# Gathers of key rows let go twelve groups ahead instead of sixteen

## The diff under test

The wait on the values is counted in groups, from group 12 on, and reaches twelve groups back. It now holds for tile 1 too. In tile 1 the gathers of group 5 also wait for the first turn, those of groups 6 and 7 for the first and second scores.

```diff
+        AHEAD = NG + NG // 2
...
                 for q in range(FIXED // QD if i == 0 else 0, P // QD):
-                    if i >= 2 and q % (GQ // QD) == 0:
-                        pool.wait_ge(a_pv, NG * (i - 2) + q // (GQ // QD) + 1)
+                    g = q // (GQ // QD)
+                    if q % (GQ // QD) == 0:
+                        if i == 1 and g == NG - 3:
+                            pool.wait_ge(a_gt, 1)
+                        elif i == 1 and g > NG - 3:
+                            pool.wait_ge(a_s, g - (NG - 3))
+                        if NG * i + g >= AHEAD:
+                            pool.wait_ge(a_pv, NG * i + g - AHEAD + 1)
                     gather_rows(i, q)
```

## What the kernel has to compute

```python
I = jnp.einsum('bths,h->bts', s_i, idx_w)
I = jnp.where(local[None], jnp.inf, I)
I = jnp.where(causal[None], -jnp.inf, I)
_, idx = jax.lax.top_k(I, kk)
key_c = (c_kv @ W_uk)[bi, idx].reshape(B_, L_, kk, N_HEAD, D_HEAD)
value = (c_kv @ W_uv)[bi, idx].reshape(B_, L_, kk, N_HEAD, D_HEAD)
...
scores = (jnp.einsum('bhld,bhlkd->bhlk', q_c, k_c) + jnp.einsum('bhld,blkd->bhlk', q_r, key_r)) * scale
attn = jax.nn.softmax(scores.astype(jnp.float32), axis=-1).astype(v.dtype)
out = jnp.einsum('bhlk,bhlkd->bhld', attn, v)
```

## Where the time went without the edit

| | before |
|---|---|
| time, median of 3 runs | 1288.82 us (1287.14 to 1300.05) |
| profiled execution: own time, span | 1293.12 us, 1291.3 us |
| busy: PE, DVE, ACT, POOL | 1038.5, 787.5, 706.9, 583.4 us |
| mean granted TensorE clock | 0.852 |
| gathers on POOL (L796) | 496, 974 ns each, 482.9 us busy |
| POOL idle before a gather: until PE's values, until idx_T | 109.5 us (35 times), 48.2 us (3 times) |
| ACT attn_out (L1928), idle before, most of it | 216.1 us, 139.0 us until "remote" |

### One profiled run, no edit

The page is one execution under the profiler, slowest core; times in us unless marked ns, Lnnn a source line. Parts: engine busy times, 40 slices in busy tenths (PEclk is TensorE's granted clock), DMA queues, the critical chain, the costliest instruction groups (busy, mean ns, idle before and its releaser), DMA issues. The chain is left out here.

```text
span 1291.3 us, 20562 instructions
## 1 busy us (share of the span) xinstructions
PE 1038.5 (80%) x7246; PEld 785.8 (61%) x7246; DVE 787.5 (61%) x1466; ACT 706.9 (55%) x1928; POOL 583.4 (45%) x618
## 2 busy tenths in 40 slices
PE   8999999999874887777877887877786784719987
PEld 5888676676533565555656665756665663608744
DVE  5888755756554776666677575656655672603336
ACT  5776554746454657545665575465564551515645
POOL 0210343533463656556566665565565636162001
PEclk9999999999885878778787887787887785858989
DMA  7000010000053242251232221212212203021000
GB/s 218 14 18 2 1 37 1 1 1 1 26 134 92 56 116 65 52 121 33 63 75 66 60 61 32 55 41 49 59 33 57 60 17 62 10 62 42 1 1 32
DMA packets 58884, 62.18 MB, mean 48 GB/s; under 512 B 27776, under 2 KB 43296, under 8 KB 58400
## 3 DMA queue, kind: packets, MB, share of 16 engines
q1 hardware_dynamic: 42912, 36.48, 10.8%
q0 software_dynamic: 15872, 24.41, 9.0%
HBM read 52.72 MB, written 8.13 MB: 47 GB/s over the span
## 5 line engine op out<-in xcount | busy, mean ns | idle before, releaser
L796 POOL DMA_INDIRECT gathered_rows<-key_table,idx_T x496 | 482.9, 974 | 351.0 <-issue 129.5
L844 PE MATMUL bank<-gate_w 128*128 128x384 f32 x384 | 167.8, 495 | 65.3 <-DVE x L2465 27.3
L2448 DVE TENSOR_TENSOR turned_rows<-bank,rank_rope 96x512 f32<-96x512 f32 x128 | 87.6, 684 | 193.8 <-remote 107.3
L844 PEld LDWEIGHTS bank<-gate_w 128*128 128x128 f32 x384 | 85.8, 230 | 118.4 <-issue 84.1
L1928 ACT ACTIVATE attn_out<-bank 32x128 f32<-32x128 f32 x128 | 33.5, 262 | 216.1 <-remote 139.0
L2422 DVE SCALAR_TENSOR_TENSOR index_sums<-index_relu,iw,index_sums 128x512 f32<-128x512 f32 (+4 forms) x114 | 76.2, 669 | 82.8 <-ACT index_relu L1882 55.0
L844 PE MATMUL bank<-probs_window,local_values 80*32 80x128 f32 x256 | 58.6, 316 | 68.8 <-issue 44.1
L1309 PE MATMUL bank<-ident,gathered_rows 128*96 128x128 f32 x512 | 90.5, 306 | 18.4 <-DVE turned_rows L2448 10.7
L1882 ACT ACTIVATE index_relu<-bank 128x512 f32<-128x512 f32 (+4 forms) x152 | 75.1, 509 | 43.9 <-remote 21.1
L844 PE MATMUL bank<-index_k_hi,index_q 128*128 128x512 f32 (+5 forms) x160 | 81.8, 515 | 19.1 <-ACT index_relu L1882 8.7
L2458 DVE CUSTOM_DVE_ANT_0 masked_scores<-bank,score_mask 128x208 f32<-128x208 f32 x124 | 46.4, 374 | 60.3 <-issue 25.5
(11 more groups left out here) (310 smaller groups left out, 2559.5 us busy)
## 6 DMA issues: line engine op xcount, KB each, us to landing
queries_in<-q_rot SPq DMA_DIRECT2D x32, 256.0 KB
gathered_rows<-key_table,idx_T POOLq DMA_INDIRECT x496
q_rot<-rotated SPq DMA_DIRECT2D x16, 256.0 KB
queries_in<-q_lat SPq DMA_DIRECT2D x16, 256.0 KB
h<-in_h SPq DMA_DIRECT2D x2, 1024.0 KB, 8.3
q_lat<-q_latent_sb SPq DMA_DIRECT2D x8, 256.0 KB
local_values<-key_table SPq DMA_DIRECT2D x15, 80.0 KB
rope_tables<-in_cos_ql SPq DMA_DIRECT2D x4, 256.0 KB
```

The lines of the kernel that those rows point to most:

```text
L796: pool.indirect_dma_start(out=G[i % 2][:, gather_place(i, q), :], out_offset=None, in_=key_table[0:index_width(i), :], in_offset=bass.Indi ...
L844: return pe.matmul(out_, lhsT, rhs, start=start, stop=stop, **kw)
L2448: v.tensor_tensor(GT[n % 2].rearrange("r (j p) -> r j p", j=4), bank[2][0:ROW, :].rearrange("r (j p) -> r j p", j=4), rank_rope[:].unsquee ...
```

## On the chip

Faster: a run takes 2.2% less time than it did.

The changed kernel takes 1262.17 us (median of 10 runs, 1256.09 to 1271.65), the kernel before, run beside it, 1292.1 us: the ratio is 0.9778, with a 95% interval of 0.9742 to 0.9814. It is faster by 2.2%, some 29 us.

A forecast was written before the change was run, and what follows sets the result against it. No engine is full; the loop of waits TensorE, VectorE, ScalarE, TensorE sets the pace, with two halts during gather bursts. About 23 us at the end plus 8.6 at the start, off 1288.8, gives 1258 us, range 1236 to 1284.

The forecast's parts named there:

- TensorE, VectorE and ScalarE halt because GpSimd issues gathers without a pause: Start and end of the loop: unbroken gather bursts stall the other engines, with waits of 6.52 and about 25 us.
- the end gives back 23 of 24.8 us: Last tile: releasing its gathers one group at a time recovers about 23 of TensorE's 24.8 us wait.
- the start gives 8.6 us: Tile 1's last 16 gathers move after the first values, shortening the first burst; about 8.6 us gained.
- gathers in the middle only shift: Middle of the loop: gathers shift by four groups at the same rate, with no term in the sum.
- the waits on the first turn and scores do nothing: Tile 1: these waits add nothing, since the wait on values already covers them.
- The way to 1314 us: Halts come wherever gathers are in flight; one adds 25 us in the fuller loop. Slower by over 1%: 0.09.
- The sum of 31 us: Whole kernel: about 23 us from the end plus about 8.6 us from the start, off 1288.8 us.

The follow-up runs named there:

- the seven kernels: The old kernel, the changed one and the follow-up kernels, including the old one with distance growing from 12 to 16 groups, ratio 1.0056.

## Looking back

### Why the prediction was right

The prediction was 1258 us, between 1236 and 1284, faster by over 1% at 0.70; measured were 1262.17 us and 2.2%. The loop works in 16 tiles of 128 queries, each with 32 gathers of key rows that GpSimd issues (16 in the first), and the "copy of values" below is ScalarE's copy of a group's attention result, which waits for a signal of TensorE.

- *That TensorE, VectorE and ScalarE halt because GpSimd issues gathers without a pause.* Right, and the main cause of the gain. With 2.1 us of filler between the groups of gathers of the last two tiles, and no wait on TensorE added, the old kernel became 3.3% faster (0.9670), and the longest wait of the copy of values that the profile calls "remote" fell from 25.6 to 3.1 us. With 20 gathers let go in one run in the changed kernel, a 17.3 us wait came back, and the kernel lost 0.7%. Twelve groups is only one way to break the run.
- *That the end gives back 23 of 24.8 us.* The place was right and the size close. The twelve-group wait for the last two tiles alone made the kernel 2.1% faster (0.9792), 27 us. But the prediction saw one halt there and there were two, the first at 1088 us with 21.4 us of ScalarE's time. Between the ends of tiles 11 and 13 (tiles are counted from 0) the change saves 26.7 us (132.7 become 106.0), and tile 14, beside which the gathers of the last tile now go out, takes 12.4 us more than before (29.8 become 42.1).
- *That the start gives 8.6 us.* The first tile is done 14.2 us earlier, more than forecast, but little of it lasts. With the last two tiles at sixteen groups again, the change was worth 5.6 us in all (0.9957, interval 0.9923 to 0.9990, which still allows 8.6). Beside the repaired end it can't be told from nothing: the whole change is at 0.9778 and its end alone at 0.9792, with intervals that overlap. In the profile of the kernel with the end undone 14.5 us still stood before tile 12 and 4.8 us at the end, so in that one profile most was lost in tile 12. What the traces suggest, and no run isolates: ahead of tile 14's gathers GpSimd stood still for 19.3 us in the old kernel, having run sixteen groups ahead, and TensorE was busy 17.96 us of that stop; in the kernel with the end undone tile 14's gathers follow tile 13's without a stop.
- *That gathers in the middle only shift.* Borne out: tiles 1 to 11 take 566.0 us before and 569.8 after, and 567.1 and 575.5 in the two kernels that differ from the old one only at the end.
- *That the waits on the first turn and scores do nothing.* The program's order says so: when GpSimd reaches them it has already waited for values that come after that turn and those scores. They were not tried by themselves.
- *The way to 1314 us, a halt like that at the end falling into the fuller loop.* It did not come: the longest wait of the copy of values on "remote" in the changed kernel is 5.9 us. A small form of it did: behind runs of eight gathers VectorE's rotation of the gathered rows waits up to 9.95 us (12.4 us in the old kernel).
- The sum of 31 us against 29 measured is partly luck: the end gave more than its term and the start, in the whole kernel, less; measured apart they are 27 and 5.6 us.

How issuing a gather holds TensorE's signals is open, and so is whether the break helps or the lower mean rate of gathers that comes with it. The load of the DMA engines (16.4% for the gathers during the longest halt), gathered data still on its way (nothing moved in the last 3.7 us ahead of the signal) and the loading of code (no packets in that halt) are out as causes.

### What to carry to other kernels

When several engines resume at one moment after a wait that the profile cannot attribute, look for the one signal that all of them waited for, and for what another engine was doing without a break until just before. Being far ahead with loads is not free: when indices come late, a deep allowance turns into one long run of gather issues, and a break of 2.1 us between groups in the last two tiles gained 3.3% here. A gain measured at one place of a loop is to be followed to the end: 14 us at the first tile were 5.6 us of the kernel's time with the end as it was, and none that can be told with the end repaired.

### What the runs showed of the hardware

- One gather of 128 rows of 384 bytes occupied GpSimd for 0.94 us and came every 1.25 us. The Trainium skill, "DMA: Bandwidth & Descriptors", Anatomy of one DMA (the gpsimd path), calls descriptor generation small and variable and says that many descriptors can be emitted before the incremental cost shows; here a gather took 0.94 us of the engine each time, and 28 in a row took 35 us. No run varies the number of rows in a gather.
- During such runs signals of TensorE reached other engines late, the one for the values up to 26 us after the matmuls that raise it stand in the trace of the old kernel, and 4 to 5 us after the last issue of the run. Long runs go with long waits. In the loops of the seven kernels (from 430 us on) the longest wait of ScalarE or VectorE on "remote", within a run or up to 5.5 us behind it, was at most 4.5 us for four gathers, 9.95 us for eight, 2.6 to 6.5 us for twelve, 17.3 us for twenty (one run), 19.3 to 21.4 us for twenty-four and 25.6 to 27.7 us for twenty-eight (three runs each). With a gap of 2.1 us after every fourth gather, in the last two tiles, these waits stayed under 4 us.
